# K, q and V projected near their use, small first loads, routing in parts: an attention and mixture-of-experts block

**Profile.** One profiled execution on the slowest core, in us unless ns is written; L12 is line 12 of the kernel. 1 busy time (PEld: TensorE's weight loads), 2 busy tenths in 40 slices (PEclk: granted clock), 3 DMA queues, 4 the chain that ended last, 5 costly groups with the idle time before them and its releaser, 6 DMA issues.

```text
span 868.9 us, 18013 instructions
## 1 busy us (share of the span) xinstructions
PE 821.1 (94%) x6366; PEld 691.6 (80%) x6367; DVE 485.8 (56%) x1001; ACT 418.4 (48%) x1152; POOL 465.2 (54%) x544
## 2 busy tenths in 40 slices
PE   7899999999999999999999999997859999899994
PEld 5688888888888888888888888886758888688873
DVE  4376556566565565656555555657466443555552
ACT  4445555555555545555455554554322233465551
POOL 3566656656556566565655656553361610566653
PEclk9999999999999999999999999997879999899998
DMA  8900000000000000000000000000161301922111
GB/s 266 314 29 2 19 1 19 18 2 17 0 17 17 0 17 0 17 6 11 17 0 17 0 0 0 1 2 1 33 277 34 90 28 38 409 42 33 24 24 17
DMA packets 17438, 40.38 MB, mean 46 GB/s; under 512 B 2322, under 2 KB 13338, under 8 KB 16122
## 3 DMA queue, kind: packets, MB, share of 16 engines
q1 hardware_dynamic: 13664, 35.82, 12.2%
q0 software_dynamic: 3184, 3.30, 2.3%
q10 hardware_dynamic: 554, 0.78, 0.3%
HBM read 32.06 MB, written 8.16 MB: 46 GB/s over the span
## 4 chain that ended last, share of the span: by engine, by line
PE 86%; DVE 6%; ACT 3%; DMA 2%; issue 1%; POOL 1%; POOLq 0%; DVEq 0%
PE ps L568 11%; PE ps L555 10%; PE ps L672 10%; PE ps L650 8%; PE ps L634 8%; PE ps L553 7%; PE ps L796 6%; PE ps L662 6%; PE ps L723 5%; PE ps L807 4%; PE ps L574 4%; PE ps L753 3%; PE ps L560 1%; ACT probs L870 1%; PE ps L815 1%
## 5 line engine op out<-in xcount | busy, mean ns | idle before, releaser
L474 POOL TENSOR_TENSOR probs<-probs,rinv 100x722 f32<-100x722 f32 x128 | 178.0, 1390 | 143.7 <-DVE rinv L1067 143.7
L1062 DVE TENSOR_REDUCE nmax<-ps 100x2 f32<-100x722 f32 x128 | 116.2, 908 | 124.7 <-PE ps L634 124.6
L870 ACT ACTIVATE probs<-ps,nmax 100x361 f32<-100x361 f32 x256 | 141.6, 559 | 66.0 <-DVE nmax L1062 64.2
L846 ACT ACTIVATE v_sb<-ps 121x512 f32<-121x512 f32 x96 | 57.4, 598 | 182.3 <-PE ps L574 182.3
L672 PE MATMUL ps<-ident,probs 100*121 100x100 f32 x768 | 108.6, 278 | 0.9 <-POOL probs L474 0.9
L672 PEld LDWEIGHTS ps<-ident,probs 100*121 100x121 f32 x768 | 94.2, 189 | 9.6 <-POOL probs L474 1.3
L1078 DVE COPY pT<-ps 121x600 f32<-121x600 f32 x128 | 98.2, 767 | 0.6 <-PE ps L672 0.6
L459 POOL TENSOR_TENSOR q_hi<-q_raw,one 128x100 fp32r<-128x100 f32 x128 | 45.1, 353 | 89.9 <-ACT q_raw L841 89.9
L524 POOL TENSOR_TENSOR w_up_lo<-w_ex,w_up_hi 128x1408 fp32r<-128x1408 f32 x16 | 53.6, 3348 | 71.3 <-ACT w_up_hi L940 34.2
L553 PEld LDWEIGHTS ps<-xnT,wq_sb 128*128 128x128 f32 x512 | 74.3, 191 | 12.4 <-issue 3.6
L650 PEld LDWEIGHTS ps<-pT,v_sb 121*64 121x64 f32 x1536 | 69.2, 139 | 17.1 <-issue 15.0
(11 more groups left out here) (173 smaller groups left out, 1965.7 us busy)
## 6 DMA issues: line engine op xcount, KB each, us to landing
w_ex<-experts SPq DMA_DIRECT2D x7, 2176.0 KB, 13.0
...
```

The source lines that it names most:

```text
L474: pool.tensor_tensor(probs[:, buf, :, 0:LKV], probs[:, buf, :, 0:LKV], rinv[:, buf, :].unsqueeze(2).broadcast_to([LQ, 2, LKV]), ALU.mult). ...
L870: last = act.activation(probs[:, buf, h, 0:LKV], ps_s[:LQ, h, 0:LKV], ACT.Exp, bias=nmax[:, buf, h:h + 1], scale=1.0, accum_out=rsum[:, bu ...
L1062: dve.tensor_reduce(nmax[:, buf, :], ps_s[:LQ, :, 0:LKV], AX.X, ALU.max, negate=True).then_inc(nmax_ready, 1)
```

**Old kernel.**

| what | value |
|---|---|
| median of three runs | 872.64 us |
| time of the profiled execution | 870.79 us |
| its span, first to last instruction | 868.9 us |
| TensorE busy | 821.1 us (94%) |
| VectorE, ScalarE, GpSimd busy | 485.8, 418.4, 465.2 us |
| chain that ended last | TensorE 86%, VectorE 6%, ScalarE 3%, DMA 2% |

**Task.**

```
x    [16, 100, 256]   ctx [16, 361, 192]    16 heads of 64
xn   = layernorm(x)
q    = xn @ Wq ;  k, v = split(ctx @ Wkv)
p    = softmax(q k^T / 8)                    per batch and head
x    = x + (p v) @ Wproj + bproj
xn   = layernorm(x)
shared  = (silu(xn @ sw1.T) * (xn @ sw3.T)) @ sw2.T          704 hidden
probs   = sigmoid(clip(xn @ router_w.T + routing_bias, -50, 50))   7 experts
e, p    = top-1 of probs
routed  = p * swiglu(xn, expert e)           704 hidden
w       = clip(0.5 + p + 1e-8, 0.5, 2)
out     = x + 0.5 / w * shared + routed / w
```

**Patch.**

- **K and q two pairs ahead.** `AHEAD = 2`: step n projects the pair n + 2, and `kT_hi`, `kT_lo`, `q_hi`, `q_lo` hold two pairs, not eight. Before the first scores TensorE makes two pairs. The last step with a pair is 125.
- **V half a batch ahead.** `v_sb` holds one batch. `v_unit` sets the order: in g = 1 to 4 units 2 to 5 of the same batch, in g = 5 and 6 units 0 and 1 of the next. Two units are made before the first scores.
- **First loads.** Wkv and Wq come in parts: first the 256 columns of two pairs; x of batches 0 and 1, and of 2 and 3, by themselves. ACT and DVE split y of batch 0. The other parts of Wkv are split before and in step 0. The second Wkv parts and Wproj are split in steps 0 to 2.
- **y one batch ahead.** POOL splits y of batch b + 1 in the first four steps of batch b, not that of b + 2 in the second to fifth.
- **x1 kept.** In step g = 7 ACT copies the normalised row of the batch before into `xr`; POOL's eight operations are gone. `xn` and `x1T` move into `hT`'s space.
- **Shared weights** are split in three parts in steps 126 to 128, `x_hi` and `x_lo` of chunk 0 in step 122.
- **Routing in parts.** `choose(0, 14)` in step 124, its exponential in step 126, `weigh(1, 0, 14)` in chunk 0; the same for the last two batches behind hidden unit 5. The counting matmuls follow the down projection of chunk 0, and the pieces of the position chain stand between the units of chunk 1.

```diff
-GROUPS = ((0, 4), (4, B))
-V_BANKS = (7, 0, 1)
-KQ_BANKS = (6, 4, 2, 3)
+GROUPS = ((0, 2), (2, 4), (4, B))
+AHEAD = 2
+V_BANKS = (7, 5)
+KQ_BANKS = (6, 3)
+K_FIRST = AHEAD * 128
...
-WS_PARTS = 4
+KNOWN = B - 2
...
+        kT_hi = sb("kT_hi", [128, AHEAD, LKE], F32R)
+        kT_lo = sb("kT_lo", [128, AHEAD, LKE], F32R)
+        q_hi = sb("q_hi", [128, AHEAD, LQ], F32R)
+        q_lo = sb("q_lo", [128, AHEAD, LQ], F32R)
+        q_raw = sb("q_raw", [128, AHEAD, LQ])
...
+        def v_unit(b, g):
+            if 1 <= g < 5:
+                return b, g + 1
+            return (b + 1, g - 5) if 5 <= g < 7 else (b, None)
+        def pairs_left(it, u, ahead):
+            return not static(it) or it * PER + u + ahead < STEPS
...
-            sp.dma_start(w_raw[:, 1], wkv[:, 1]).then_inc(ld_wkv[1], 16)
-            sp.dma_start(w_raw[:, 0], wkv[:, 0]).then_inc(ld_wkv[0], 16)
+            wq_in = wq.rearrange("(k p) n -> p k n", p=128)
+            x_in = x.rearrange("b q c -> q b c")
+            sp.dma_start(w_raw[:, 0, :, 0:K_FIRST], wkv[:, 0, :, 0:K_FIRST]).then_inc(ld_wk[0], 16)
+            sp.dma_start(wq_sb[:, :, 0:K_FIRST], wq_in[:, :, 0:K_FIRST]).then_inc(ld_wq[0], 16)
             sp.dma_start(ident[:], eye).then_inc(ld_id, 16)
-            sp.dma_start(wq_sb[:], wq.rearrange("(k p) n -> p k n", p=128)).then_inc(ld_wq, 16)
+            sp.dma_start(w_raw[:, 1, :, 0:512], wkv[:, 1, :, 0:512]).then_inc(ld_wv[0], 16)
+            sp.dma_start(w_raw[:, 0, :, K_FIRST:HD], wkv[:, 0, :, K_FIRST:HD]).then_inc(ld_wk[1], 16)
+            sp.dma_start(wq_sb[:, :, K_FIRST:HD], wq_in[:, :, K_FIRST:HD]).then_inc(ld_wq[1], 16)
+            sp.dma_start(w_raw[:, 1, :, 512:HD], wkv[:, 1, :, 512:HD]).then_inc(ld_wv[1], 16)
+            sp.dma_start(y_raw[:, 1], ylay[:, 1]).then_inc(y_loaded[1], 16)
+            sp.dma_start(x_sb[:, 2:4, :], x_in[:, 2:4, :]).then_inc(ld_x[1], 16)
+            sp.dma_start(wp_raw[:], wproj.rearrange("(g p) n -> p g n", p=128)).then_inc(ld_wp, 16)
...
-                if not (static(it) and n > STEPS - PAIRS):
-                    split_q(n + PAIRS, (u - 1) % PAIRS)
+                if past(n, 0) and pairs_left(it, u, AHEAD - 1):
+                    split_q(n + AHEAD, u + 1)
...
-            pool.wait_ge(rstd_ready, B + 2)
-            for c in range(CHUNKS):
-                rows = slice(c * CHB, (c + 1) * CHB)
-                pool.tensor_tensor(xr[:, rows, 0:C], x_sb[:, rows, :], mv[:, rows, 0:1].broadcast_to([LQ, CHB, C]), ALU.subtract).then_inc(xr_step, 1)
-                pool.wait_ge(xr_step, c + 1)
-                pool.tensor_tensor(xr[:, rows, 0:C], xr[:, rows, 0:C], rstd[:, rows].unsqueeze(2).broadcast_to([LQ, CHB, C]), ALU.mult).then_inc(xr_ready, 1)
...
-                if i % NKT == 0:
-                    pe.wait_ge(w_split, i // NKT + 1)
-                if i >= len(V_BANKS):
-                    pe.wait_ge(v_ready, i - len(V_BANKS) + 1)
-                project_v(i, 0, ps[:, V_BANKS[i % len(V_BANKS)], :])
-                finish_v(i, 0, ps[:, V_BANKS[i % len(V_BANKS)], :])
+            pe.wait_ge(w_split, 1)
+            for g in range(AHEAD):
+                project_k(g, 0, kq_banks[g])
+            for g in range(AHEAD):
+                finish_k(g, 0, kq_banks[g], halves[g])
             pe.wait_ge(ld_id, 16)
             pe.wait_ge(xn_ready, 2)
...
-            for g in range(PAIRS):
-                if g >= len(KQ_BANKS):
-                    pe.wait_ge(kq_lo_ready, g - len(KQ_BANKS) + 1)
-                project_kq(0, g, 0, ps[:, KQ_BANKS[g % len(KQ_BANKS)], :])
-                finish_kq(g, 0, ps[:, KQ_BANKS[g % len(KQ_BANKS)], :])
-            pe.wait_ge(v_ready, VU)
+            for g in range(AHEAD):
+                project_q(0, g, kq_banks[g]).then_inc(kq_in_psum, 1)
+            pe.wait_ge(w_split, 2)
+            for i in range(2):
+                project_v(i, 0, v_banks[i])
+            for i in range(2):
+                finish_v(i, 0, v_banks[i], halves[i])
...
-                    pe.wait_ge(v_ready, VU * (b + 1) + g - 1)
+                vb, vi = v_unit(b, g)
+                has_v = vi is not None and steps_left(it, u) and not (static(vb) and vb >= B)
+                vpar = par if g < 5 else 1 - par
+                if has_v:
+                    if static(it) and vb == 0 and vi == NKT:
...
-                    project_v(g - 1, 1 - par)
...
+                has_k = pairs_left(it, u, AHEAD)
+                if has_k:
+                    gk, bk = (u + AHEAD) % PAIRS, it * 2 + (u + AHEAD) // PAIRS
+                    kpar = (u + AHEAD) // PAIRS % 2
+                    if static(it) and n == 0:
+                        pe.wait_ge(w_split, 3)
+                        pe.wait_ge(ld_wq[1], 16)
+                    if gk == 0:
                         pe.wait_ge(xnT_ready, b + 2)
-                    pe.wait_ge(kq_lo_ready, n + PAIRS)
-                    project_kq(b + 1, g, 1 - par)
-                    if 1 <= g < 1 + VU:
-                        finish_v(g - 1, 1 - par)
-                    finish_kq(g, 1 - par)
+                    pe.wait_ge(kq_lo_ready, n + AHEAD)
+                    project_q(bk, gk, ps_kq)
+                    project_k(gk, kpar, ps_kq)
+                if has_v:
+                    finish_v(vi, vpar, ps_v)
+                if has_k:
+                    finish_k(gk, kpar, ps_kq).then_inc(kq_in_psum, 1)
...
                 if u == PER:
-                    pe.wait_ge(wsh_ready, WS_PARTS)
+                    pe.wait_ge(wsh_ready, CC)
                     shared_up(0, 0)
+                if u == PER + 1:
+                    shared_up(0, 1)
             each_step(pe, step, after)
...
+            def w_round(v, cols):
+                act.activation(w_hi[:, v, :, cols], w_raw[:, v, :, cols], ACT.Copy)
+                act.activation(w_lo[0:64, v, 1, cols], w_raw[0:64, v, 1, cols], ACT.Copy).then_inc(w_rounded, 1)
+            act.wait_ge(y_loaded[0], 16)
+            act.activation(ya_hi[:, 0, :], y_raw[:, 0, 0, :], ACT.Copy)
+            act.activation(yb_hh[:, 0, :], y_raw[:, 0, 1, :], ACT.Copy).then_inc(y_rounded, 1)
+            act.wait_ge(ld_wk[0], 16)
+            w_round(0, slice(0, K_FIRST))
+            act.wait_ge(ld_wv[0], 16)
+            w_round(1, slice(0, 512))
...
+                vb, vi = v_unit(b, g)
+                if vi is not None and steps_left(it, u) and not (static(vb) and vb >= B):
+                    v_copy(VU * vb + vi + 1, vi)
+                if pairs_left(it, u, AHEAD):
+                    kq_hi(n + AHEAD + 1, u + AHEAD)
...
+                if static(it) and STEPS - AHEAD <= n < STEPS - AHEAD + CC + 1:
+                    round_shared(n - (STEPS - AHEAD))
+                if g == PAIRS - 1 and steps_left(it, u):
+                    if not (static(b) and b == 0):
+                        act.wait_ge(x1n_ready, b)
+                        act.activation(xr[:, bass.ds(b - 1, 1), 0:C].rearrange("p o c -> p (o c)"), xn[:, 1, :], ACT.Copy).then_inc(xr_ready, 1)
                     act.wait_ge(xt_ready, b + 3)
                     if not (static(b) and b + 2 >= B):
...
+            def after(it, u):
+                if u == PER - AHEAD - 4:
+                    split_x(0)
+                if u == PER - AHEAD:
+                    prob_of_logits(1, 0, KNOWN)
...
-                    variance(1)
+                if static(it) and STEPS - AHEAD <= n < STEPS - AHEAD + CC + 1:
+                    rest_of_shared(n - (STEPS - AHEAD))
...
+            def choose(lo, hi):
...
+                dve.wait_ge(logit_ready, hi)
+                link(dve.tensor_scalar(logit[:, lo:hi], logit[:, lo:hi], 50.0, -50.0, ALU.min, ALU.max))
+                link(dve.tensor_reduce(lmax[:, lo:hi], logit[:, lo:hi], AX.X, ALU.max))
+                dve.tensor_scalar(kmax[:, lo:hi], lmax[:, lo:hi], SATURATED, None, ALU.min).then_inc(lmax_ready, 1)
+                link(dve.tensor_scalar(key[:, lo:hi], logit[:, lo:hi], SATURATED, None, ALU.min))
+                link(dve.tensor_tensor(tmp[:, lo:hi], key[:, lo:hi], over_e(kmax), ALU.is_equal))
+                link(dve.tensor_tensor(tmp[:, lo:hi], tmp[:, lo:hi], here, ALU.mult))
+                link(dve.tensor_reduce(dmax[:, lo:hi], tmp[:, lo:hi], AX.X, ALU.max))
+                dve.tensor_tensor(onehot[:, lo:hi], here, over_e(dmax), ALU.is_equal).then_inc(onehot_ready, 1)
...
+                if u == PER + 1:
+                    mult_h(0, 0)
+            each_step(dve, step, after)
             last_b = B - 1
             dve.wait_ge(x1_ready, B)
```

More of the change, by code:

```diff
@@ L622, in step @@
                 b, par = it * 2 + u // PAIRS, (u // PAIRS) % 2
-                more = not static(it) or b + 1 < B
                 if steps_left(it, u):
@@ L627, in step @@
                         pe.wait_ge(exp_done, n)
-                    if not more or not past(n, 0):
+                    if static(it) and (n == 0 or n == STEPS - 1):
                         pe.wait_ge(kq_lo_ready, n + 1)
@@ L633, in step @@
```

(12 more changed lines are left out.)

451 lines of the change are left out of this document (235 added, 216 removed).

**Outcome.** Faster: a run takes 1.7% less time than it did.

The changed kernel took 856.11 us, the median of four runs (852.76 to 858.60), where the kernel before took 872.18 beside it: a ratio of 0.983, 95% interval 0.9802 to 0.9858. Timed once more later, beside other runs, it was 0.9857 (0.9835 to 0.9879). (The quotient of the two medians, 0.982, lies in the interval.) Forecast were 850.3 us, in a range from 842 to 859: the kernel became faster, as forecast, but came out 5.8 us slower than that. The profiled execution took 856.86 us, its span 855.1. Against the 870.79 us from which the forecast's sum was made, that is a gain of 13.9 us and not of 22.3.

What follows compares the result with a forecast made beforehand. Batches were taken as bound by TensorE's back-to-back matmuls, the time to be had lying in its waits at both ends. Gains of 12.2 and 11.1 less 1.0 make 22.3 us: 850.3 against the median 872.64, range 842 to 859.

Steps and rivals of the forecast that it cites:

- the forecast's own band: Whole kernel: 846 to 856 us around the forecast of 850.3, given a chance of 0.62.
- rival (a): Both ends: the clock stays down, only half is gained; start 7, end 8, less 1, so 858.6 us; chance 0.17.
- Start, 12.2 us: Before step 8: weight work moves behind the first scores; step 8 at 61.2 instead of 73.37, 12.2 us gained.
- the 15 to 18: Start of the first scores, in us; a time within this was named as a sign of being right.
- the 2.1 us added for the clock: Steps before step 8: an allowance of 2.1 us because TensorE works in bits there; step 8 at 61.2.
- The circle of remainder, maximum and kT_lo: First steps: DVE subtracts weights, then takes maximum and kT_lo, on which TensorE's pair waits; 6.6 us each in steps 2 and 3.
- The rule on DVE and POOL at the start: Steps 0 to 3: DVE's weight splits and POOL's y splits exclude each other; 4 us in all, step 8 near 65.
- Batches: Between the two ends: no loss if q_lo's 1.85 us of slack and ACT's copy hold; 36.4 to 36.6 us each.
- rival (d): Every step: q is late, 0.3 us in each of 126 steps, so the kernel is slower at 888 us; chance 0.04.
- From step 120, 11.1 us: Step 120 to the first shared chunk's end: 69.2 us instead of 80.26, 11.1 gained, as TensorE's waits for row and one-hot go.
- the matmuls at the lower clock: Stretch from step 120: 2.5 us added for matmuls at the lower clock, within its 69.2.
- Chunk 1, 1.0 us lost: Chunk 1: the chain from counts to positions now stands between its shared units; TensorE loses about 1.0 us (0 to 3).

Runs made afterwards that it cites:

- warm_start: The changed kernel plus filler matmuls, whose result nobody reads, in TensorE's waits ahead of the first transposes, the first q and in steps 0 to 2: 854.54 us.
- rest_later: The changed kernel with VectorE's half of the splits of V's second weights and Wproj one step later than ScalarE's half in the first steps: 849.36 us.
- xr_on_pool: The changed kernel with x1 kept undone: POOL computes the normalised x1 again in eight operations, and ScalarE's 16 copies go: 864.81 us.
- order_all: The changed kernel with VectorE's first-step remainders and x_lo of chunk 0 a step later, tokens counted earlier, no fillers: 845.76 us.

**Why the prediction was right, and where it was not.**

- **The time.** 856.11 us lies in the stated range, but outside the forecast's own band (846 to 856) and nearer to rival (a)'s 858.6 than to 850.3; the second median, 857.84, is nearer still. The range held because it had been drawn into (a). Of the parts, the start came near the forecast (10.3 to 10.9 us gained, where (a) had 7), the end and chunk 1 worse than even (a) had them (5.5 gained and 3.5 lost, where (a) had 8 and 1).
- **Start, 12.2 us: 10.3 in the profile, 10.9 on average.** The mechanism was right, and 61.2 lies within the spread of 60.7 to 64.1. The terms were short at the head: first scores at 18.85 (18.7 to 20.4 in the profiles of the same code), not 16.2, and outside the 15 to 18 that the prediction had named as its sign. The normalised rows were done at 12.6, not 11.9; q's eight matmuls took 1.54 us (from 14.02) and the two V units 3.6 instead of 1.9. Only part of that is the clock. With the granted clock at 1.00 (warm_start) the two units still take 2.5 us: the 0.95 of the earlier trace rows counts four matmuls, and a unit has a fifth, for the rest of y, which the prediction's price leaves out. Steps 0 to 2 took 11.70 where 11.6 was forecast, and 4 to 8 took 18.13 where 18 was; so the 2.1 us added for the clock covered about half of what was missing elsewhere.
- **The circle of remainder, maximum and kT_lo** was read rightly (steps 2 to 4 took 14.35 us, forecast 13.3) and taken as given. rest_later shows that some 4 us of it were the order and not the work.
- **The rule on DVE and POOL at the start.** By it step 8 would have stood near 65; it stood at 63.03. The first 128x512 remainder took 0.69 us with POOL idle (at 10.43) and 0.98 at 24.43, beside POOL's rounding of y, so there was some of it; Wproj's took 1.23, the 1.22 of a 128x1024 one in the earlier trace rows, since VectorE's wait for ScalarE kept them clear of POOL. Once that wait was gone (rest_later) they took 1.42 and 1.95.
- **Batches:** 36.40 us, none lost. In steps 8 to 119 q_lo ended 2.2 us (median) ahead of the scores that need it, and never behind them, though once only 0.28 ahead; so rival (d) had nothing to go by, with less to spare than it seemed.
- **From step 120, 11.1 us: 5.5.** This is the step that failed, and it had named its own limit (wrong over 74; it was 74.75). Two terms were too small: the matmuls at the lower clock, 2.5 for some 5.5 (1.7 in the first unit, 2.8 in the down projection, 1.0 ahead of the first unit), and step 123, in which x_lo waits for ScalarE ahead of the maximum, 1.1, for which the sum had nothing. These are 4.1 of the 5.5 us by which the end came out longer than forecast; the other 1.4 are not traced. With fillers, so at the upper clock, the end took 68.91. That this is close to the forecast's 69.2 is luck, as those hold 2.5 for the lower clock. The waits of 4.27 and 6.55 us of the earlier trace rows went as said, down to 0.64 and 0.79 plus 1.17.
- **Which part did it.** x1 kept was priced only in words. By xr_on_pool it is worth 9.4 us and the routing in parts 2.7, each beside all the other parts; together they are more than the end gained (80.2 to 73.5 on average), so they are no shares of that gain: without x1 kept, all the other parts together made the end 2.7 us longer than before. K and q two pairs ahead, V half a batch ahead, y one batch ahead and the shared weights in three parts were not undone by any run, so their shares stay open.
- **Chunk 1, 1.0 us lost: 3.5.** The term was mis-sized: 1.6 to 2 us are the chain between the units, 1.5 the clock in the down projection, which the sum had left out.
- **Rival (a)** had its cause right, the clock that falls behind waits, and priced it at 8.3 us over the forecast; the fillers of the tail brought 5.3 to 7.1 by the medians. The rows at 606 to 618 show one fall, from 0.99 to 0.50. The Trainium skill ("TensorE: Matmul & The Clock Gate", section "HAM oscillation — how this bites in real kernels") tells of a matmul loop whose clock drops again at every wait; these rows agree for that wait, but the falls here did not come at every wait (order_all).
